# Two pairs at a time on TensorE: products of two pairs, their side work, then the sums of the two pairs before, with the picks dealt one block to a pair

## The diff under test

TensorE now issues the products of pairs p-1 and p (p odd), then the side work of both places, then the sums of pairs p-3 and p-2; before it issued the products of one pair, its side work, and the sums of the pair before. The ring `u` grows from six halves to eight and `x_cols` shrinks from 16 slots to 14, while the ring `t_ps` stays at three halves. A pick place takes one block of rows instead of two, so a group's eight blocks are spread over eight pairs, and the second part of layer 2 and layer 3 move to earlier places. The rest takes out the code for tables of unequal height, which no picked group uses; a one-hot block on ScalarE is squared in one instruction over 2048 columns instead of two over 1024.

```diff
...
-PICK_V = [[10 if f in (4, 5) else 8 for f in g] for g in PICKED]
-V_AT = [[sum(v[:r]) for r in range(SLOTS)] for v in PICK_V]
-V_SUM = [sum(v) for v in PICK_V]
-STAGE_AT = [sum(V_SUM[:g]) * EMB for g in range(PG + 1)]
+PICK_V = 8
+PART = SLOTS * PICK_V * EMB
 PARTS = 3
...
 T_RING = 3
-U_RING = 6
+U_RING = 8
 X_RING = 12
-X_COLS = 16
+X_COLS = 14
...
-PICK_AT = {11: (0, 0), 12: (0, 1), 13: (0, 2), 14: (0, 3), 26: (1, 0), 27: (1, 1), 29: (1, 2), 30: (1, 3),
-           44: (2, 0), 45: (2, 1), 47: (2, 2), 48: (2, 3)}
+PICK_AT = {p: (g, v) for g, at in enumerate((5, 29, 39)) for v, p in enumerate([*range(at, at + 4), *range(at + 5, at + 9)])}
 PIECES = list(PICK_AT.values())
 
-OWN_PICKS = {0: [(2, 0), (2, 1)], 1: [(2, 2), (2, 3)]}
-OWN_HOTS = {(0, 0): [(2, 0)], (0, 1): [(2, 1)], (1, 0): [(2, 2)], (1, 1): [(2, 3)]}
+OWN_PICKS = {0: [(2, 0), (2, 1), (2, 2), (2, 3)], 1: [(2, 4), (2, 5), (2, 6), (2, 7)]}
+OWN_HOTS = {(0, 0): [(2, 0), (2, 1)], (0, 1): [(2, 2), (2, 3)], (1, 0): [(2, 4), (2, 5)], (1, 1): [(2, 6), (2, 7)]}
...
-MLP_PLACES = ((2,), (15,), (16,), (17,), (18,), (19,), (20, 21, 22, 23), (36, 37, 38, 39), (41, 42))
+MLP_PLACES = ((2,), (15,), (16,), (17,), (18,), (19,), (20, 21, 22, 23), (24, 25, 26, 27), (28,))
...
-                for half in (0, 1):
-                    if v >= PICK_V[g][2 * half]:
-                        continue
-                    column = v + (8 if PICK_V[g][2 * half] == 10 else 0)
-                    op = nc.scalar.activation(hot[:, n % HOT_RING, 2 * half:2 * half + 2, :],
-                                              wide[:, (c * PG + g) % 2, 2 * half:2 * half + 2, :], ACT.Square,
-                                              bias=iota_sb[:, 1, column:column + 1])
-                op.then_inc(hot_square, 1)
+                nc.scalar.activation(hot[:, n % HOT_RING, :, :], wide[:, (c * PG + g) % 2, :, :], ACT.Square,
+                                     bias=iota_sb[:, 1, v:v + 1]).then_inc(hot_square, 1)
                 act.wait_ge(hot_square, hots_made(c, g, v, False))
-                used = slice(0 if v < PICK_V[g][0] else 2, SLOTS)
-                nc.scalar.activation(hot[:, n % HOT_RING, used, :], hot[:, n % HOT_RING, used, :], ACT.Relu,
+                nc.scalar.activation(hot[:, n % HOT_RING, :, :], hot[:, n % HOT_RING, :, :], ACT.Relu,
                                      bias=1.0, scale=-1.0).then_inc(hot_act, 1)
...
             def pick(c, g, v):
+                if v == 0:
+                    side_free(("pick", c, g))
...
-                        if v < PICK_V[g][r]:
-                            at = (V_AT[g][r] + v) * EMB
-                            last = nc.tensor.matmul(side_ps[r * EMB:(r + 1) * EMB, :], parts[g][:, part, at:at + EMB],
-                                                    hot[:, n % HOT_RING, r, :], start=v == 0 and part == 0,
-                                                    stop=v == PICK_V[g][r] - 1 and part == PARTS - 1)
+                        at = (PICK_V * r + v) * EMB
+                        last = nc.tensor.matmul(side_ps[r * EMB:(r + 1) * EMB, :], parts[g][:, part, at:at + EMB],
+                                                hot[:, n % HOT_RING, r, :], start=v == 0 and part == 0,
+                                                stop=v == PICK_V - 1 and part == PARTS - 1)
                 last.then_inc(hot_used, 1)
-
-            def pick_piece(c, g, k):
-                if k == 0:
-                    side_free(("pick", c, g))
-                for v in piece_blocks(g, k):
-                    pick(c, g, v)
...
                     products(c, p, 0)
                     products(c, p, 1)
-                    if c > 0:
-                        for n, places in enumerate(MLP_PLACES):
-                            if p in places:
-                                if p == places[0]:
-                                    side_free(("mlp", c - 1, n))
-                                mlp_step(c - 1, n, side_ps[:, :], places.index(p), len(places))
-                    if c == 0 and p in OWN_PICKS:
-                        for g, k in OWN_PICKS[p]:
-                            if k == 0:
-                                pe.wait_ge(part_low, 2 * (g + 1))
-                            pick_piece(0, g, k)
-                    if c + 1 < CHUNKS and p in PICK_AT:
-                        pick_piece(c + 1, *PICK_AT[p])
-                    if p > 0:
-                        if c == 0 and p == 1:
+
+                    if p % 2 == 0:
+                        continue
+                    for q in (p - 1, p):
+                        if c > 0:
+                            for n, places in enumerate(MLP_PLACES):
+                                if q in places:
+                                    if q == places[0]:
+                                        side_free(("mlp", c - 1, n))
+                                    mlp_step(c - 1, n, side_ps[:, :], places.index(q), len(places))
+                        if c == 0 and q in OWN_PICKS:
+                            for g, v in OWN_PICKS[q]:
+                                if v == 0:
+                                    pe.wait_ge(part_low, 2 * (g + 1))
+                                pick(0, g, v)
+                        if c + 1 < CHUNKS and q in PICK_AT:
+                            pick(c + 1, *PICK_AT[q])
+                    if p > 1:
+                        if c == 0 and p == 3:
                             pe.wait_ge(dw_in, 16 * SLOTS)
-                        if c == 0 and 4 * (p - 1) == DW_EARLY:
+                        if c == 0 and p - 3 == DW_EARLY // 4:
                             pe.wait_ge(dw_late_in, 16 * SLOTS)
 
-                        if c > 0 and p == 1:
+                        if c > 0 and p == 3:
                             pe.wait_ge(h_out, c)
-                        sums(c, p - 1)
+                        sums(c, p - 3)
+                        sums(c, p - 2)
                     elif c > 0:
+                        sums(c - 1, NP - 2)
                         sums(c - 1, NP - 1)
                         if c == 1:
                             pe.wait_ge(small_in, 16 * len(small))
                             pe.wait_ge(ident_in, 16)
+            sums(CHUNKS - 1, NP - 2)
             sums(CHUNKS - 1, NP - 1)
             for n in range(MLP_STEPS):
                 mlp_step(CHUNKS - 1, n, last_ps(n))
...
```

More of the change, by code:

```diff
@@ L60 @@
 STAGE_SLOT = 3
-assert STAGE_AT[-1] <= (X_RING - STAGE_SLOT) * BT * ROW
+assert PG * PART <= (X_RING - STAGE_SLOT) * BT * ROW
 TURNS = CB // 32
 COLS_AT = {FIRST[s] - 3: s for s in range(PG, GROUPS)}
-PICK_AT = {11: (0, 0), 12: (0, 1), 13: (0, 2), 14: (0, 3), 26: (1, 0), 27: (1, 1), 29: (1, 2), 30: (1, 3),
-           44: (2, 0), 45: (2, 1), 47: (2, 2), 48: (2, 3)}
+PICK_AT = {p: (g, v) for g, at in enumerate((5, 29, 39)) for v, p in enumerate([*range(at, at + 4), *range(at + 5, at + 9)])}
 PIECES = list(PICK_AT.values())
-OWN_PICKS = {0: [(2, 0), (2, 1)], 1: [(2, 2), (2, 3)]}
-OWN_HOTS = {(0, 0): [(2, 0)], (0, 1): [(2, 1)], (1, 0): [(2, 2)], (1, 1): [(2, 3)]}
+OWN_PICKS = {0: [(2, 0), (2, 1), (2, 2), (2, 3)], 1: [(2, 4), (2, 5), (2, 6), (2, 7)]}
+OWN_HOTS = {(0, 0): [(2, 0), (2, 1)], (0, 1): [(2, 2), (2, 3)], (1, 0): [(2, 4), (2, 5)], (1, 1): [(2, 6), (2, 7)]}
 DW_EARLY = 4 * 8
-def piece_blocks(g, k):
-    return [v for v in (2 * k, 2 * k + 1) if v < max(PICK_V[g])]
 MLP_KINDS = [("rows", 0), ("turn", 0)] + [("layer1", m) for m in range(M1)] + [("layer2", m) for m in range(M2)] \
@@ L92, in block_no @@
 def block_no(c, g, v):
-    at = [(gg, vv) for gg, k in PIECES for vv in piece_blocks(gg, k)]
-    return c * len(at) + at.index((g, v))
-BLOCKS = sum(len(piece_blocks(*piece)) for piece in PIECES)
+    return c * BLOCKS + PIECES.index((g, v))
+BLOCKS = len(PIECES)
 def by_vector(c, v):
@@ L109, in hots_made @@
     first = min(n, BLOCKS)
-    rest = [by_vector(1, vv) for gg, k in PIECES for vv in piece_blocks(gg, k)]
+    rest = [by_vector(1, vv) for gg, vv in PIECES]
     later = sum(rest[i % BLOCKS] == vector for i in range(max(n - BLOCKS, 0)))
@@ L120, in side_uses @@
             if c == 0 and p in OWN_PICKS:
-                out += [("pick", 0, g) for g, k in OWN_PICKS[p] if k == 0]
+                out += [("pick", 0, g) for g, v in OWN_PICKS[p] if v == 0]
             if c > 0:
@@ L146, in tower @@
         w_sb = sb("w_sb", [128, W_COLS])
-        parts = [sb(f"parts{g}", [PICK_P, PARTS, V_SUM[g] * EMB], BF16) for g in range(PG)]
+        parts = [sb(f"parts{g}", [PICK_P, PARTS, PART], BF16) for g in range(PG)]
         wide = sb("wide", [PICK_P, 2, SLOTS, CB], FP16)
         hot = sb("hot", [PICK_P, HOT_RING, SLOTS, CB], BF16)
-        iota_sb = sb("iota_sb", [PICK_P, 2, 18])
+        iota_sb = sb("iota_sb", [PICK_P, 2, PICK_V])
         dw = sb("dw", [128, NH * 2, DENSE])
@@ L183, in tower @@
         stage = x_rows[0:PICK_P, STAGE_SLOT:, :, :].rearrange("p a b n -> p (a b n)")
```

(82 more changed lines are left out.)

## The program it belongs to

```python
e = jnp.stack([tbl_f[ids[:, f]] for f in range(40)], axis=1)        # 2048 x 40 x 32, f32
xi, xj = e[:, idx_i, :], e[:, idx_j, :]                             # the 780 pairs of fields
t = jnp.einsum('bpe,pef->bpf', xi, W)                               # W: 780 x 32 x 32
p = jnp.einsum('bpf,bpf->bp', t, xj)
h = p @ dense_w + dense_b                                           # 780 -> 16
z = (h - mu) * rsqrt(var + 1e-3) * gamma + beta                     # mean and variance over the 16
h = jnp.concatenate([z, dense_ctx], axis=1)                         # 2048 x 32
h = jnp.maximum(h @ W_top1 + b_top1, 0.0)                           # 32 -> 512
h = jnp.maximum(h @ W_top2 + b_top2, 0.0)                           # 512 -> 256
y = h @ W_top3                                                      # 256 -> 1
```

## Baseline

| what | value |
|---|---|
| median of 3 runs | 654.3 us (652.34 to 656.66) |
| the profiled execution's own time | 656.9 us |
| span of its core | 653.9 us |
| mean granted TensorE clock | 0.969 of full speed |
| PE (TensorE matmul) busy | 617.1 us, 94% of the span |
| DVE (VectorE) busy | 534.9 us, 82% |
| POOL (GpSimd) busy | 433.1 us, 66% |
| ACT (ScalarE) busy | 186.6 us, 29% |
| chain that ended last | PE 76%, POOL 12%, issue 5%, ACT 3%, DVE 3% |
| first and last product matmul (L603) | start at 28.5 us and 617.7 us |

### Its profile

The page is one execution under the profiler, slowest core; times in us unless marked ns, Lnnn a source line. Parts: engine busy times, 40 slices in busy tenths (PEclk is TensorE's granted clock), DMA queues, the critical chain, the costliest instruction groups (busy, mean ns, idle before and its releaser), DMA issues.

```text
span 653.9 us, 10878 instructions
## 1 busy us (share of the span) xinstructions
PE 617.1 (94%) x4544; PEld 184.4 (28%) x4544; DVE 534.9 (82%) x550; ACT 186.6 (29%) x178; POOL 433.1 (66%) x453
## 2 busy tenths in 40 slices
PE   2689798999999999999999999999999999999977
PEld 1222231232232232232223332232223232222232
DVE  6869587889987878988978887988977988998920
ACT  3223360450400830900640641820550010000012
POOL 6777777777777777777777777777777777700000
PEclk9999798899998999999999999999998999999968
DMA  7880010010010010010020010000001001000000
GB/s 215 207 252 14 13 46 14 14 47 14 14 49 14 14 47 15 13 46 15 14 48 14 14 47 14 13 14 13 15 15 16 14 15 15 14 3 0 1 3 0
DMA packets 21963, 22.29 MB, mean 34 GB/s; under 512 B 11110, under 2 KB 19174, under 8 KB 21658
## 3 DMA queue, kind: packets, MB, share of 16 engines
q0 software_dynamic: 14368, 7.42, 7.5%
q1 hardware_dynamic: 5426, 14.05, 6.9%
q10 hardware_dynamic: 2120, 0.14, 0.2%
HBM read 21.61 MB, written 0.06 MB: 33 GB/s over the span
## 4 chain that ended last, share of the span: by engine, by line
PE 76%; POOL 12%; issue 5%; ACT 3%; DVE 3%; DMA 1%; ACTq 0%; SPq 0%; DVEq 0%
PE t_ps L603 28%; PE h_ps L618 25%; POOL x_rows L259 12%; PE side_ps L582 6%; PE t_ps L608 5%; PE side_ps L641 4%; DVE u L445 2%; PE side_ps L638 2%; PE t_ps L641 1%; ACT hot L345 1%; ACT hot L351 1%; PE t_ps L638 1%; PE side_ps L645 1%; PE side_ps L631 1%; PE side_ps L630 1%
## 5 line engine op out<-in xcount | busy, mean ns | idle before, releaser
L259 POOL DMA_INDIRECT x_rows<-in_table,index x448 | 432.2, 965 | 138.6 <-issue 136.2
L445 DVE TENSOR_TENSOR u<-t_ps,x_cols 128x1024 f32<-128x1024 f32 x400 | 464.8, 1214 | 69.8 <-PE t_ps L603 59.2
L603 PE MATMUL t_ps<-x_cols,w_sb 32*128 32x512 f32 x1440 | 244.8, 649 | 8.5 <-DVE u L445 7.6
L618 PE MATMUL h_ps<-u,dw 128*16 128x512 f32 x1600 | 223.2, 606 | 0.0
L603 PEld LDWEIGHTS t_ps<-x_cols,w_sb 32*128 32x128 f32 x1440 | 79.6, 185 | 177.9 <-issue 123.6
L345 ACT ACTIVATE hot<-wide,iota_sb 128x1024 bf16<-128x1024 f16 x72 | 78.4, 1135 | 79.3 <-PE side_ps L582 76.4
L582 PE MATMUL side_ps<-hot,parts 128*32 128x512 bf16 x1152 | 75.9, 400 | 20.1 <-DVE hot L504 18.2
L618 PEld LDWEIGHTS h_ps<-u,dw 128*16 128x16 f32 x1600 | 35.1, 95 | 130.3 <-issue 102.4
L351 ACT ACTIVATE hot<-hot 128x2048 bf16<-128x2048 bf16 x36 | 68.8, 1911 | 1.1
L504 DVE TENSOR_SCALAR hot<-wide,iota_sb 128x2048 bf16<-128x2048 f16 x60 | 45.5, 772 | 7.5 <-PE side_ps L582 7.5
L582 PEld LDWEIGHTS side_ps<-hot,parts 128*32 128x32 bf16 x1152 | 27.0, 99 | 79.0 <-issue 31.4
(11 more groups left out here) (54 smaller groups left out, 100.9 us busy)
## 6 DMA issues: line engine op xcount, KB each, us to landing
x_rows<-in_table,index POOLq DMA_INDIRECT x448, 2.4
wide<-wide_scratch SPq DMA_DIRECT2D x12, 512.0 KB
x_rows<-in_pick_tables SPq DMA_DIRECT2D x3, 512.0 KB, 5.4
dw<-in_dense_w SPq DMA_DIRECT2D x4, 336.0 KB, 10.5
w_sb<-in_w_pairs SPq DMA_DIRECT2D x1, 1216.0 KB
w_sb<-in_w_pairs SPq DMA_DIRECT2D x1, 960.0 KB, 16.2
w_sb<-in_w_pairs SPq DMA_DIRECT2D x1, 704.0 KB, 10.0
w_sb<-in_w SPq DMA_DIRECT2D x1, 512.0 KB
```

The costliest lines, as they stand in the source:

```text
L259: pool.indirect_dma_start(x_rows[:, ring_of(c, s), n, :], None, table, bass.IndirectOffsetOnAxis(ap=index[:, s - PG, c, n:n + 1], axis=0), ...
L445: nc.vector.tensor_tensor(u[:, n % U_RING], t_ps[:, n % T_RING], x_cols[:, g:g + 1, :].to_broadcast([128, 2, CB]), ALU.mult).then_inc(u_ok, 1)
L603: last = nc.tensor.matmul(t_ps[:, n % T_RING, i, :], w_sb[rows, at:at + ROW], x_cols[rows, x_of(c, a), :], start=True, stop=True)
L618: last = nc.tensor.matmul(h_ps[32 * r:32 * r + DENSE, :], dw[:, 4 * p + r, :], u[:, n % U_RING, i, :], start=p == 0, stop=p == NP - 1)
```

## A guess before measuring

TensorE was taken to bound the kernel; 1.24 us more per group less 0.17 gave 107 us over 100 groups, less 45 and a few, about 60 us slower: 714 us, range 686 to 745.

## Measured

Run time went up by 10.4%.

The changed kernel takes 723.0 us against 654.7: 1.104 times as long, 95% interval 1.100 to 1.108.

What follows compares the result with a forecast made beforehand.

Steps and rivals of the forecast that it cites:

- The chain of a double group: TensorE's products, one VectorE multiply, fourth half, then two sums in a row: 5.34 us plus side work, against 4.10 before.
- the longer products of diagonal pairs: In TensorE's double group, diagonal pairs hide in the wait for the multiply: 0.17 us per group taken off.
- its 1.17 us for the fourth half: On TensorE, time from the end of the awaited multiply to the next work, read from the old order: 1.17 us.
- The rival: Back-to-back products and sums on TensorE save about 0.34 us per group, outlasting the ring's wait: near 625 us; faster 0.06.
- 1.83 us for two sums: Two neighbouring sums on TensorE, an estimate: 0.98 us as before and 0.85 without the turn.
- 45 us off its 107: Loss of 1.07 us per group, 107 us over 100 groups; 45 us estimated off because VectorE already held the old order back.
- "a few" us for the evenly dealt picks and the neighbouring layer matmuls: Side work on TensorE: evenly dealt picks and neighbouring layer matmuls, each 1.12 us, gain a few us.
- the sum of 60: Whole kernel: the 107 us loss less 45 us and a few gives about 60 us slower.

## Afterwards

### Why the prediction was right

The main cause of the 68.3 us (723.0 against 654.7) is that TensorE takes two pairs at a time, a double group, against a product ring that holds three of the group's four halves. With the old order put back and everything else of the change kept, the kernel took 642.4 us instead of 723.0.

- **The chain of a double group was right.** The prediction held that the fourth half of products must wait until VectorE has multiplied the first half of the same group, so that products, one multiply, the fourth half and two sums stand in a row, 5.34 us plus side work. A plain group (one without side work) of the changed kernel takes 5.35 us, and TensorE stands idle 0.47 us before each fourth half. Taking half the columns from the first multiply of every group brought 723.0 us to 677.5; taking them from the fourth multiply left 725.2. The same VectorE work was worth 45 us in one place and nothing in the other. The prediction also held that the longer products of diagonal pairs hide in the wait: a plain group with one took 5.35 us too, where in the old order it cost 0.40 us (4.95 against 4.55).
- **The wait is the smaller part in groups with side work.** With the fourth half issued behind the side work the kernel took 696.1 us, and a group with two blocks of picks 6.22 us instead of 6.64. The other 0.84 us against the old order at its best (5.38 us for the same work) are the products themselves: a half by itself uses two of the four row groups and takes 1.06 us, as long as the two halves of a whole pair in all four (1.07 us). The prediction had this inside its 1.17 us for the fourth half, without naming it.
- **Waiting blocks what is ready.** The sums behind the fourth half needed only multiplies of the group before, and the last of these had ended near 565.97 us, while TensorE idled until 567.84 us. The Trainium skill states in "TensorE: Matmul & The Clock Gate", Part 3, The mechanism, that matmuls start and end strictly in order; the trace agrees, with that 0.47 us of idle while sums were ready.
- **The gain of fewer turns is small where it can be read.** The rival held that halved turns between products and sums would save about 0.34 us per group and outlast the wait, for 625 us. Two neighbouring sums take 1.84 us against 2 x 0.98 before, and 1.82 against 2 x 0.96 behind picks: 0.10 to 0.12 us saved, about as the prediction's own sum had it (1.83 us for two sums). What a turn saves on the side of the products is hidden by the split of the group, and no run shows it. The Trainium skill's "TensorEngine Tiling (Array Packing)", Key Properties, says that changing the tiling mode drains TensorE; the trace agrees in direction, with those 0.10 to 0.12 us, but no run shows that a drain is their cause.
- **Two terms were mis-sized and partly cancelled.** The prediction took 45 us off its 107 because VectorE already held the old order back. The order cost 80.6 us by itself (723.0 less 642.4), so only about 26 us were to be taken off. Spread over 100 groups, 45 us are 0.45 each, and that is what a plain group shows: the old order took 4.55 us there, where TensorE's own work is 4.10. But only 29 of the 100 groups are plain. With side work TensorE itself paced much of the old order, and there was less or nothing to take off: two pairs with a layer matmul each took 6.22 us against 7.27 in the double order, two with one block of picks each 5.38 at best against 6.64. And "a few" us for the evenly dealt picks and the neighbouring layer matmuls were 12.3 for all that the change did beside the order: the kernel with the old order took 642.4 us against 654.7. So 19 us too much were taken off for VectorE and too little for the picks; that the sum of 60 came near the measured 68.3 is in part luck.

What stays open: what exactly made the shortened first multiply give 45.5 us, where the 0.53 us of a plain group would give 53 over 100 groups (a lower granted clock is the likely part, by an estimate of 7 us); and how much of the 12.3 us the dealing of the picks earned by itself. No run had a product ring of four halves, the direct test of what the ring costs.

### What to carry to other kernels

Before a loop on one engine is unrolled, compare the size of the group with the ring between it and its consumer: a group of four on a ring of three puts the consumer's time for the first element into the producer's own loop, here 1.2 us in each 5.35 (TensorE has the third half of products to do meanwhile and stands idle for 0.47 us of it). Where matmuls share the array by row groups, a wait between two of them also splits the pack: here the four halves of a group took 2.98 us in place of 2.14. Work that has to be done anyway is best dealt out so that each round of the loop keeps both engines near their own pace: with one block of picks a pair in the old order, and the layers moved too, the kernel took 642.4 us against 654.7.

### What the runs showed of the hardware

Not expected was how little half a pack saves: the products of one half, two matmuls of 32x512 in two row groups, took 1.06 us to the next work, and the four of a whole pair 1.07 us. Directly behind a whole pair a half took 0.85 us (1.92 us for three halves). The Trainium skill says as much of one tile in "TensorE: Matmul & The Clock Gate", Why this matters for your kernels: a single matmul of 32 rows takes the time of one of 128, and the gain lies in running tiles at once. The trace agrees with 1.06 beside 1.07.
